# A two-layer graph network on one core: 128 instead of 125 partitions for nodes and edges, packed sort records of three numbers, and a new split of the sort's columns

### What is the reference?

```python
xn = layernorm(x)
agg = segment_sum(xn[dst] * edge_weight[:, None], src)
x = x + relu((xn + agg) @ W1 + b1) @ W2 + b2 + linear_attention0(xn)
x = x + moe_top1_with_capacity(layernorm(x))          # 8 experts, hidden 1024
xn = layernorm(x)
xi, xj = leaky(xn @ V1 + c1), leaky(xn @ V2 + c2)
att = sigmoid((xi @ wa1 + ba1)[src] + (xj @ wa2 + ba2)[dst])
x = x + segment_sum(att[:, None] * xj[dst], src) + xn + linear_attention1(xn)
return x + moe_top2(layernorm(x))                     # 8 experts, hidden 1024
```

### What does the change do?

Nodes and edges move to 128 partitions. 25 tiles of 128 make NP = 3200 node rows, of which the last 75 are padding; the edge arrays are padded to 128 x 391. Every per-node tensor, table and DMA that had 125 rows has 128. Padded edges have a source past all nodes and weight zero; a mask `row_valid` takes the padded rows out of the second attention's sums, and GpSimd clears them at the end of the first combine, after VectorE's last sum and ahead of the statistics of the last tile.

A sorted edge carries three numbers: dst (12 bits) and the row are packed into the bits of one float, whose exponent holds the row; the weight's two parts stay. Each column then needs three products and a `hot_row` of 3 x 128. The scattered record still has four floats, the last of them zero. After the loop VectorE takes the packed number apart by shifts and masks.

The loop has 23 rounds of 17 columns: 7 scattered, as halves of four and three, and 10 placed. ScalarE makes the `hot_tile` of four columns of a round (VectorE still of six), and there are five buffers. Node tiles 23 and 24 have no round any more; they are normalised, kept and multiplied after the loop.

```diff
-P, T = 125, 25
+P, T = 128, 25
+NP = P * T
-EC = E // P
+EC = -(-E // P)
...
-SH = 4
-EC_R = EC // T
+SH = (4, 3)
+SC = sum(SH)
+ER = 23
+EC_R = EC // ER
+KEY = 74
...
-        HS = 4
-        BY_SCALAR = (3, 7)
-        hot_p = [sb(f"hot_row{i}", [P, 4, 128], F32R) for i in range(HS)]
+        HS = 5
+        BY_SCALAR = (1, 3, 6, 8)
+        NS = len(BY_SCALAR)
+        hot_p = [sb(f"hot_row{i}", [P, 3, 128], F32R) for i in range(HS)]
...
-                with g.Fori(0, T) as r:
+                with g.Fori(0, ER) as r:
                     for h in range(2):
                         g.wait_ge(staged[h], r * 2 + 2)
                         g.sem_inc(begun, 1)
-                        for j in range(SH):
+                        for j in range(SH[h]):
...
-                with s.Fori(0, T) as r:
-                    for h in range(2):
-                        s.wait_ge(stage_free[h], r + 1)
...
+                with s.Fori(0, ER) as r:
+                    for h in range(NS):
+                        if h < 2:
+                            s.wait_ge(stage_free[h], r + 1)
...
+                    keep_tile(r)
+                for t in range(ER, T):
+                    keep_tile(t)
...
-                ch.mark(v.tensor_copy(rec[:, :, 0], dst_i[:, :]))
+                ch.mark(v.tensor_scalar(low_bits, dst_i[:, :], 2047, 12, ALU.bitwise_and, ALU.logical_shift_left))
+                ch.mark(v.tensor_scalar(top_bit, dst_i[:, :], 11, 31, ALU.logical_shift_right, ALU.logical_shift_left))
+                ch.mark(v.memset(rec[:, :, 3], 0.0))
...
+                ch.mark(v.tensor_tensor(low_bits, low_bits, top_bit, ALU.bitwise_or))
...
-                ch.mark(v.tensor_scalar(rec[:, :, 1], src_f[:, :], 1.0, None, ALU.add))
+                key = rec[:, :, 0].bitcast(I32)
+                ch.link(v.tensor_scalar(top_bit, src_f[:, :], float(KEY + 1), None, ALU.add))
+                ch.link(v.tensor_scalar(top_bit, top_bit, 23, None, ALU.logical_shift_left))
+                ch.mark(v.tensor_tensor(key, low_bits, top_bit, ALU.bitwise_or))
...
-                with v.Fori(0, T) as r:
...
+                with v.Fori(0, ER) as r:
+                    norm_tile(r)
+                    for j in range(EC_R - SC):
...
+                for t in range(ER, T):
+                    norm_tile(t)
...
-                for i in range(4):
+                for i in range(3):
                     value = k.edges[:, 0:ET, i]
                     ln.mark(v.tensor_tensor(value, value, pS[i][:, 0:ET], ALU.add))
...
+                with pe.Fori(0, ER) as r:
...
+                for t in range(ER, T):
+                    gram(t)
...
+                if layer == 0:
+                    g.wait_ge(summed_c, 1)
+                    g.affine_select(out=k.x[:, T - 1, :], in_=k.x[:, T - 1, :], compare_op=ALU.is_ge, fill=0.0,
...
-                g.memset(vv[:, :, D], 1.0).then_inc(init, 1)
...
+                            s.activation(vv[:, :, D], k.valid[:, bass.ds(r * GT, GT)], ACT.Copy).then_inc(v_ready, 1)
...
+        "x": padded(x["x"], NP, 0).reshape(T, P, D).transpose(1, 0, 2),
+        "src": padded(x["src"], P * EC, NP).reshape(P, EC), "dst": padded(x["dst"], P * EC, 0).reshape(P, EC),
```

More of the change, by code:

```diff
@@ L38 @@
 CHUNKS0 = X * ROW0 // CH
-NCH = (2 * N + X * (CH - 1)) // CH
+NCH = (2 * NP + X * (CH - 1)) // CH
 PK = KD * FF
@@ L256, in prepare @@
         Ul, srow = early[0:1, at:at + D], early[0:1, at + D:at + 2 * D]
+        key_i = [early[:, 2 * PK - 1024 + i * 512:][:, 0:ET].bitcast(I32) for i in range(2)]
         nconst = sb("n_const", [1, 1])
@@ L260, in prepare @@
         pu = pg
-        pS = [c.enter_context(nc.psum_tensor(f"p_sorted{i}", [128, 512], F32)) for i in range(4)]
+        pS = [c.enter_context(nc.psum_tensor(f"p_sorted{i}", [128, 512], F32)) for i in range(3)]
         psr = c.enter_context(nc.psum_tensor("p_sumrow", [128, 512], F32))
-        IOTAS = 13
+        IOTAS = 14
         x_in, edges_in, w_in = sem("x_in"), sem("edges_in"), sem("w_in")
@@ L331, in _ @@
                                         base=0, pattern=[[1, 128]], channel_multiplier=-1))
+                ch.mark(g.affine_select(out=k.valid[:, :], in_=k.ones[:, 0:T], compare_op=ALU.is_ge, fill=0.0,
+                                        base=N - 1, pattern=[[-P, T]], channel_multiplier=-1))
                 ch.mark(g.tensor_copy(k.iota[:, :], iota_i[:, :]))
@@ L354, in _, with keep_tile @@
                 one_ahead(s, kept, hot_act)
-                with s.Fori(0, T) as r:
-                    for h in range(2):
-                        s.wait_ge(stage_free[h], r + 1)
[L358 to L364, removed]
+                def keep_tile(t):
+                    s.wait_ge(xs_ready, t + 1)
+                    for rows in (k.xn, k.acc):
+                        s.activation(rows[:, bass.ds(t, 1), :], xs[:, 0:D].unsqueeze(1), ACT.Copy).then_inc(kept, 1)
@@ L523, in _, with gram @@
                 edge(True, False)
-                with pe.Fori(0, T) as r:
-                    n = EC_R - 2 * SH
+                def gram(t):
+                    pe.wait_ge(xs_ready, t + 1)
+                    for i in range(KD):
+                        nc.tensor.matmul(pg[i][:, 0:D + 1], xs[:, i * 128:(i + 1) * 128], xs[:, :],
+                                         start=False, stop=False)
+                    nc.tensor.matmul(psr[0:1, 0:D], k.ones[0:P, 0:1], xs[:, 0:D], start=False, stop=False)\
+                        .then_inc(gram_step, 1)
+                with pe.Fori(0, ER) as r:
+                    n = EC_R - SC
                     for j in range(n):
-                        pe.wait_ge(hot_made, r * (2 * n - 2) + 2 * j + 2 - sum(c <= j for c in BY_SCALAR))
+                        pe.wait_ge(hot_made, r * (2 * n - NS) + 2 * j + 2 - sum(c <= j for c in BY_SCALAR))
                         if j in BY_SCALAR:
-                            pe.wait_ge(hot_act, 1 + r * 2 + BY_SCALAR.index(j) + 1)
-                        for i in range(4):
+                            pe.wait_ge(hot_act, 1 + r * NS + BY_SCALAR.index(j) + 1)
+                        for i in range(3):
                             last = nc.tensor.matmul(pS[i][:, 0:ET], hot_p[j % HS][:, i, :], hot_t[j % HS][:, :],
@@ L534, in _ @@
                         if j == n // 2:
-                            pe.wait_ge(xs_ready, r + 1)
-                            for i in range(KD):
-                                nc.tensor.matmul(pg[i][:, 0:D + 1], xs[:, i * 128:(i + 1) * 128], xs[:, :],
-                                                 start=False, stop=False)
-                            nc.tensor.matmul(psr[0:1, 0:D], k.ones[0:P, 0:1], xs[:, 0:D], start=False, stop=False)\
-                                .then_inc(gram_step, 1)
+                            gram(r)
+                for t in range(ER, T):
+                    gram(t)
                 edge(False, True).then_inc(gram_done, 1)
```

99 lines of the change are left out of this document (60 added, 39 removed).

### Where does the old version spend its time?

The page is one execution under the profiler, slowest core; times in us unless marked ns, Lnnn a source line. Parts: engine busy times, 40 slices in busy tenths (PEclk is TensorE's granted clock), DMA queues, the critical chain, the costliest instruction groups (busy, mean ns, idle before and its releaser), DMA issues. The chain is left out here.

```text
span 2775.1 us, 40763 instructions
## 1 busy us (share of the span) xinstructions
PE 1949.8 (70%) x9952; PEld 1534.5 (55%) x9952; DVE 1527.0 (55%) x3587; ACT 915.9 (33%) x1995; POOL 1743.2 (63%) x1318
## 2 busy tenths in 40 slices
PE   0677776787777789559918876676766507999960
PEld 0465663444443458559916754454544507999960
DVE  7755553555555532336666556666666504666642
ACT  0222220000000013235533345555555304555530
POOL 0588884777777730177751147777777077777766
PEclk9988776777788779579968988888888558999985
DMA  8000002333333330156620023333334045666644
GB/s 303 19 2 2 2 2 65 105 105 105 104 105 104 106 48 0 64 184 237 238 57 10 29 66 108 108 107 108 108 107 101 6 125 209 238 237 237 238 151 120
DMA packets 129054, 303.34 MB, mean 109 GB/s; under 512 B 39469, under 2 KB 79104, under 8 KB 115845
## 3 DMA queue, kind: packets, MB, share of 16 engines
q0 software_dynamic: 65536, 130.82, 18.1%
q1 hardware_dynamic: 43840, 152.01, 15.0%
q10 hardware_dynamic: 19650, 20.21, 2.1%
HBM read 256.29 MB, written 46.27 MB: 109 GB/s over the span
## 5 line engine op out<-in xcount | busy, mean ns | idle before, releaser
L804 PE MATMUL p_part<-edge_rows,one_hot 128*125 128x256 f32 x1664 | 634.5, 500 | 288.6 <-DVE one_hot L692 119.6
L804 PEld LDWEIGHTS p_part<-edge_rows,one_hot 128*125 128x125 f32 x1664 | 334.2, 233 | 550.8 <-DVE one_hot L692 202.8
L636 POOL DMA_INDIRECT edge_rows<-xn_d,gather_idx x416 | 393.8, 947 | 161.8 <-issue 124.3
L636 POOL DMA_INDIRECT edge_rows<-xj_d,gather_idx x416 | 394.4, 948 | 136.5 <-issue 116.7
L342 POOL DMA_INDIRECT edges_d<-scatter_rec,scatter_idx x200 | 292.3, 1462 | 147.0 <-issue 137.7
L1224 POOL TENSOR_TENSOR w_lo_e<-w_raw_early,w_hi_e 128x2048 fp32r<-128x2048 f32 x72 | 332.3, 4632 | 68.4 <-ACT w_hi_e L1187 68.4
L739 DVE TENSOR_TENSOR node_sums<-node_sums,p_part 125x256 f32 x416 | 175.1, 421 | 199.0 <-PE p_part L804 196.8
L531 PE MATMUL p_sorted<-hot_tile,hot_row 125*128 125x416 f32 x800 | 224.5, 441 | 81.7 <-ACT hot_tile L368 57.7
L531 PEld LDWEIGHTS p_sorted<-hot_tile,hot_row 125*128 125x128 f32 x800 | 187.5, 245 | 121.6 <-ACT hot_tile L368 66.2
L1207 ACT ACTIVATE p_H_e<-p_H_e,bias_e 128x256 f32<-128x256 f32 x384 | 155.8, 444 | 230.4 <-PE p_H_e L1281 230.4
L656 ACT ACTIVATE att<-a_rows,edge_rows 128x125 f32 x416 | 160.2, 397 | 210.8 <-DMA edge_rows<-xj_d,gather_idx 210.0
(11 more groups left out here) (304 smaller groups left out, 3941.4 us busy)
## 6 DMA issues: line engine op xcount, KB each, us to landing
w_raw_early<-in_f_w SPq DMA_DIRECT2D x78, 1024.0 KB, 4.9
w_raw_e<-in_f_w SPq DMA_DIRECT2D x24, 1024.0 KB, 5.1
rows_e<-rows_d SPq DMA_DIRECT2D x50, 256.0 KB, 2.7
rows_d<-zero_rows SPq DMA_DIRECT2D x24, 512.0 KB, 9.6
y_d<-out_rows_e ACTq DMA_DIRECT2D x48, 256.0 KB, 3.1
edge_rows<-xn_d,gather_idx POOLq DMA_INDIRECT x416, 2.7
edge_rows<-xj_d,gather_idx POOLq DMA_INDIRECT x416, 2.8
bias_e<-in_f_b SPq DMA_DIRECT2D x50, 132.0 KB, 2.2
```

Of the source, the lines that this page charges most:

```text
L636: g.indirect_dma_start(out=rows[:, s, :], out_offset=None, in_=table, in_offset=bass.IndirectOffsetOnAxis(ap=idx[:, s // QT, s % QT:s % QT ...
L804: nc.tensor.matmul(part[s % 4][0:P, 0:D], hot[:, s, :], rows[:, s, 0:D], start=True, stop=True).then_inc(summed, 1)
```

### How fast was the old version?

| what | us |
|---|---|
| median of three runs | 2776.16 (2776.09 to 2781.66) |
| the profiled execution | 2776.82 |
| its span, first to last instruction | 2775.1 |
| busy PE / DVE / ACT / POOL | 1949.8 / 1527.0 / 915.9 / 1743.2 |
| granted clock of TensorE, mean over the span | 0.815 |

### What was predicted before the run?

The prediction took GpSimd's queue of indirect DMAs to bound the sort loop and several other stages. Its terms (-94 loop, +10 tail, -17.5 second combine, others) summed to -127.5 against 2776.82: 2649 us, range 2605 to 2725.

### Faster or slower?

| | before | after |
|---|---|---|
| median | 2776.12 (4 runs) | 2668.47 (4 runs, 2655.76 to 2673.78) |
| profiled execution, span | 2776.82, 2775.1 | 2655.76, 2654.0 |
| clock over the span | 0.815 | 0.841 |

The account below looks back on a forecast made before the run.

Parts of the forecast that it names:

- What an indirect DMA of 128 rows costs: Sort loop: a 128-row scatter taken at 0.946 us, bounds 0.946 and 1.19, against 1.188 for 125 rows.
- The routing's and the combines' terms: 128-row scatters and gathers there cost less: routings -7 and -13 us, first combine -4, second combine -17.5.
- rival 1: Row count isn't the cause: 128-row scatters and gathers by node keep 1.19 and 1.21; 2721 us, chance 9%.
- Fewer scatters: Sort loop: 161 scatters of 128 rows replace 200 of 125; loop 264 us against 358.4, -94 with stretching included.
- What VectorE's work stretches: Sort loop: VectorE's builds lengthen scatters by 2.4 us per round, before 2.2; bounds 1.0 and 3.3.
- TensorE "close enough to be a rival": Sort loop: TensorE needs 10.1 us per round at 0.28 per product, 1.0 under GpSimd.
- Rival 2: TensorE becomes the sort loop's bound, 14.9 us per round; 2728 us, half of that way 2684; chance 13%.
- The tail: After the last scatter nothing covers TensorE's closing: +10 us, bounds +3 and +13; unpacking the record adds +2.
- Preparation: Before the sort loop: edge arrays load sooner (-5, bounds 0 and -8), integer passes +2.4 and -1.2; -4 us.
- Rival 3: Sort loop: VectorE stretches scatters less, 1.0 us per round, and TensorE's 10.1 decides; 2625 us, chance 10%.
- Rival 4: First aggregation: one_hot of 128 columns stretches gathers as hot_tile does scatters, 416 x 0.36 = 150; 2799 us, chance 4%.
- Rival 5: Sort loop: both passes building a column shut scatters out to their end, 16.1 us per round; 2756 us, chance 2%.

Follow-up runs that it names:

- rows125: The kernel with the slow tensor_tensor hot_tile, its scatters cut to rows 0 to 124 of each staged column; 2643.1 us, ratio 0.952.
- tt_88: Slow tensor_tensor hot_tile kernel with eight scattered and nine placed columns per round, three buffers, three hot_tile builds on ScalarE; 2650.8 us, ratio 0.955.
- look3: The changed kernel with VectorE and ScalarE building only three columns ahead of TensorE instead of five; 2630.8 us, ratio 0.947.
- tile_tt: The changed kernel with VectorE's hot_tile built by a tensor_tensor comparison (slow form) instead of the fast tensor_scalar; 2627.8 us, ratio 0.947.
- the two profiles: The changed kernel's first profile, and a second one of it run again with no edit; the rerun measured 2661.2 us, ratio 0.958.
- tt6: Slow tensor_tensor hot_tile kernel with six of ten hot_tile builds on ScalarE; 2627.7 us, ratio 0.947.

### Why was the prediction right, and where it was off?

The median, 2668.5, lies in the range 2605 to 2725 and 19.5 above the forecast; the profiled execution lies 7 above it. That the latter is so near is in part luck: the sort loop lost 18.5 us less than forecast, and against it stood 6.2 in the tail, 4.6 in the two stretches from aggregation to gating and 2.6 in the preparation, all better than forecast. The 12.7 us from there to the median are not explained. By its steps:

- *What an indirect DMA of 128 rows costs.* Right: median 0.959, 0.946 taken; rows125 shows that the row count alone does it. The routing's and the combines' terms follow to within 2.5 us, and rival 1 falls.
- *Fewer scatters.* Right: tt_88, 28 us for 23 scatters.
- *What VectorE's work stretches, "I take 2.4 for 2.2".* Mis-sized, and its mechanism was wrong: 74 us are 3.2 per round, 19 more than 23 x 2.4 = 55. It isn't a price of 0.36 for each `hot_tile`. Most of it is a few scatters that a fast `hot_tile` holds for as long as VectorE has columns to build. Such holds were in the trace of before (18 scatters, 34.2 of the 54.7 us), and the sum spread them evenly over the builds. VectorE's unbroken runs are longer now; the longer lead has a part in that (look3); how large a part the split of the columns has was not tried. Without the fast form the excess is 36 (tile_tt). This one term is the loop's miss in the first profile, 264 + 19 = 283 for 282.9 measured; scatters 1.8 us longer in sum and a first wait 1.8 shorter cancel.
- *TensorE "close enough to be a rival".* Wrong: a third more products added 4.7 us to tile_tt's loop. The 0.28 per product was from a loop with the clock at 0.80; the stretch with more products was granted 1.00. Rival 2 falls.
- *The tail, +12 with the record's steps.* +5.8 and +10.8 in the two profiles; the smaller one because a hold near the end let TensorE finish. The store is covered, and faster than I allowed for.
- *Preparation.* VectorE started 7.7 earlier, near the bound of 8 that I gave the loads: -6.6 in place of -4.
- *Rival 3.* Not so: 3.2 per round, not 1.0; even tile_tt has 1.6.
- *Rival 4.* `one_hot` is as long as before, and the aggregation didn't grow.
- *Rival 5.* Full exclusion by both passes is refuted: the loop would be 371 us and is 283, and tile_tt has a VectorE that is busier than in the changed kernel and no holds. For the fast form alone it is half right. The Trainium skill, "SBUF — State Buffer", section "SBUF: two separate sides", has it that a VectorE operation in a two-port mode keeps GpSimd from writing descriptors, and that operations with two inputs from SBUF contend with GpSimd's reads only. The trace agrees with the first as to the form (6.86 us against 1.76 at most), though no row shows the mode in which `hot_tile` runs, and with the second as to a mild stretch (median 1251 against 959); but the hold lasts through up to 14 VectorE operations of both kinds, not through one instruction.

Open: what ends a hold when VectorE does not pause: seven of the 13 long scatters end 0.5 to 0.84 us after the last operation before a pause, but four end 0.16 us after a `hot_tile` and two 0.23 us after a `hot_row` with the stream going on; the scatters of 1.75 to 1.79 us in tile_tt and tt6; and the 3 us by which the stages outside the sort differ between profiles. They were not tried.

### What carries over to other kernels?

A stretch that GpSimd's DMAs take beside VectorE is not to be averaged: look at the few longest, at what VectorE does through them and at what makes it stop, since a longer lead can lengthen them and a slower form of one VectorE operation can remove them (tile_tt: 153 ns more per build, 37 us less in the loop against the first profile, 31 against the second). With that form and five builds on ScalarE the kernel takes 2616.8 us, 0.942 of before, against 0.960 for the change as it is. And an indirect DMA over 125 rows costs GpSimd more than one over 128; padding paid for itself in the stages that are a queue of them.

### What did the runs show that was not expected?

- A scatter of 0.957 us is held up to 6.86 us by VectorE's stream with a fast tensor_scalar in it; in the changed kernel how long follows the lead (6.9, 4.8, 1.3 us for five, three, two columns).
- Shorter scatters are stretched more: with 125 rows the excess beside the same VectorE work is 17 us, with 128 rows 36.
- Stores and loads between DRAM and 128 instead of 125 partitions are waited for far less: 4.7 for 17.9, 2.6 for 6.5, 14.7 for 36.5 us. No run changes the number of partitions of these alone.
